# Index bits of a weight look-up: bitwise ands on VectorE in place of folds on ScalarE and comparisons on GpSimd

## The diff under test

The four bits of an index are taken by VectorE, each with a bitwise and (8, 4, 2, 1) of the lowest byte of the int32 index, read with a step of 4 bytes, written as uint8. ScalarE's 36 folds and GpSimd's 48 comparisons are dropped. The leaves read the low bit as uint8 in place of bfloat16. The index has two buffers, so that the next chunk is loaded while one is decoded. The ands of a chunk stand at its slots 2, 4, 6 and 7 (`TAKEN_AT`). The table is no longer reordered.

```diff
-    def fold(self, act, c, k):
-        ...
-        self.nc.scalar.activation(self.folded[k], of, ACT.Abs, bias=self.fold_bias[:, k:k + 1]).then_inc(self.fold_ready, 1)
...
-        self.nc.scalar.activation(self.leaf(c, v), self.low_bit[:, c % 2], ACT.Identity, scale=self.steps[:, v:v + 1],
+        self.nc.scalar.activation(self.leaf(c, v), self.bit[:, c % 2, 3], ACT.Identity, scale=self.steps[:, v:v + 1],
...
     def vector(self, dve, due):
         for c, v in due:
+            if c < len(self.chunks) and v in self.TAKEN_AT:
+                self.take_bit(dve, c, self.TAKEN_AT.index(v))
             c, v = divmod(8 * c + v - self.LAG, 8)
...
-    def compare(self, pool, c, k):
+    def take_bit(self, dve, c, k):
         if k == 0:
-            pool.wait_ge(self.loaded, 16 * (c + 1))
+            dve.wait_ge(self.loaded[c % 2], 16 * (c // 2 + 1))
             if c >= 2:
-                pool.wait_ge(self.merged, 7 * (c - 1))
-        else:
-            pool.wait_ge(self.fold_ready, 3 * c + k)
+                dve.wait_ge(self.merged, 7 * (c - 1))
         if k == 3 and c >= 2:
-            pool.wait_ge(self.leaf_ready, 8 * (c - 1))
-        of = self.index if k == 0 else self.folded[k - 1]
-        to = self.low_bit[:, c % 2] if k == 3 else self.bit[:, c % 2, k]
-        pool.tensor_scalar(to, of, self.THRESHOLDS[k], None, ALU.is_ge).then_inc(self.compared, 1)
+            dve.wait_ge(self.leaf_ready, 8 * (c - 1))
+        dve.tensor_scalar(self.bit[:, c % 2, k], self.value[c % 2], self.BITS[k], None, ALU.bitwise_and).then_inc(self.taken, 1)
     def load(self, pool, c):
         if c < len(self.chunks):
-            if c > 0:
-                pool.wait_ge(self.fold_ready, 3 * (c - 1) + 1)
-                pool.wait_ge(self.compared, 4 * (c - 1) + 1)
-            pool.dma_start(self.index, self.chunks[c][0]).then_inc(self.loaded, 16)
+            if c >= 2:
+                pool.wait_ge(self.taken, 4 * (c - 1))
+            pool.dma_start(self.index[c % 2], self.chunks[c][0]).then_inc(self.loaded[c % 2], 16)
```

More of the change, by code:

```diff
@@ L470 @@
     CHUNK, LEAVES, MERGES, LAG = 384, 8, 7, 2
-    FOLDS = (-7.5, -4.0, -2.0)
-    THRESHOLDS = (8.0, 4.0, 2.0, 1.0)
+    BITS = (8, 4, 2, 1)
+    TAKEN_AT = (2, 4, 6, 7)
     MERGES_AFTER = {1: (0,), 3: (1, 2), 5: (3,), 7: (4, 5, 6)}
[L475 to L485, removed]
     def __init__(self, m, name, lut, lut_loaded, chunks):
@@ L490, in __init__ @@
         self.buffers = m.sb(f"{name}_buffers", [P, 8, C])
-        self.index = self.buffers[:, 0].bitcast(I32)
-        self.folded = [self.buffers[:, 1, 0:C // 2].bitcast(BF16), self.buffers[:, 1, C // 2:].bitcast(BF16), m.sb(f"{name}_folded", [P, C], BF16)[:]]
+        self.index = [self.buffers[:, n].bitcast(I32) for n in range(2)]
+        self.value = [self.buffers[:, n].bitcast(U8).rearrange("p (c byte) -> p c byte", byte=4)[:, :, 0] for n in range(2)]
         self.x0 = [self.buffers[:, 2], self.buffers[:, 3]]
@@ L495, in __init__ @@
         self.y = [self.buffers[:, 6], self.buffers[:, 7]]
-        self.low_bit = m.sb(f"{name}_low_bit", [P, 2, C], BF16)
-        self.bit = m.sb(f"{name}_bit", [P, 2, 3, C], U8)
+        self.bit = m.sb(f"{name}_bit", [P, 2, 4, C], U8)
         self.steps = m.sb(f"{name}_steps", [P, self.LEAVES])
-        self.fold_bias = m.sb(f"{name}_fold_bias", [P, 3])
-        self.set_up, self.loaded, self.stored = m.sem(f"{name}_set_up"), m.sem(f"{name}_loaded"), [m.sem(f"{name}_stored{i}") for i in range(2)]
-        self.fold_ready, self.compared = m.sem(f"{name}_fold_ready"), m.sem(f"{name}_compared")
+        self.set_up, self.loaded, self.stored = m.sem(f"{name}_set_up"), [m.sem(f"{name}_loaded{i}") for i in range(2)], [m.sem(f"{name}_stored{i}") for i in range(2)]
+        self.taken = m.sem(f"{name}_taken")
         self.leaf_ready, self.merged = m.sem(f"{name}_leaf_ready"), m.sem(f"{name}_merged")
@@ L514, in leaf @@
         return (self.x0[c % 2], self.y[0], self.xa, self.y[1], self.xb, self.y[0], self.xa, self.y[1])[v]
-    def fold(self, act, c, k):
[L518 to L521, removed]
-        else:
-            act.wait_ge(self.fold_ready, 3 * c + k)
-        if c > 0:
-            act.wait_ge(self.compared, 4 * (c - 1) + k + 2)
-        of = self.index if k == 0 else self.folded[k - 1]
-        self.nc.scalar.activation(self.folded[k], of, ACT.Abs, bias=self.fold_bias[:, k:k + 1]).then_inc(self.fold_ready, 1)
     def write_leaf(self, act, c, v):
         if v == 0:
-            act.wait_ge(self.compared, 4 * (c + 1))
+            if c == 0:
+                act.wait_ge(self.set_up, 1)
+            act.wait_ge(self.taken, 4 * (c + 1))
             if c >= 2:
@@ L547, in scalar @@
                 self.write_leaf(act, c - 1, v)
-            if c < len(self.chunks) and v in (0, 2, 4):
-                self.fold(act, c, v // 2)
     def merge(self, dve, c, k):
@@ L561, in merge @@
         if k == 0:
-            dve.wait_ge(self.compared, 4 * (c + 1))
+            dve.wait_ge(self.taken, 4 * (c + 1))
         dve.copy_predicated(to, self.bit[:, c % 2, 3 - bit], of).then_inc(self.merged, 1)
@@ L600, in gpsimd @@
                 pool.tensor_tensor(self.steps[:], pairs[:, :, 1], pairs[:, :, 0], ALU.subtract).then_inc(self.set_up, 1)
[L601 to L605, removed]
+            if c < len(self.chunks) and v == 1:
                 self.load(pool, c + 1)
@@ L3029, in layout @@
     a["a3_rope"] = rope_by_token(rope_dims, *halves)
-    a["f3_lut"] = on_every_partition(i["L3_ffn_lut"][LookedUpWeights.order()])
+    a["f3_lut"] = on_every_partition(i["L3_ffn_lut"])
     pad = PADDED[3] - FFN_HIDDEN[3]
```

## The program it belongs to

```python
w_gate = L3_ffn_lut[L3_ffn_gate_idx]     # values 0..15, int32
w_up   = L3_ffn_lut[L3_ffn_up_idx]
w_down = L3_ffn_lut[L3_ffn_down_idx]
y = (silu(x @ w_gate.T) * (x @ w_up.T)) @ w_down.T
```

## Baseline

| | |
|---|---|
| time, median of 3 (range) | 591.35 us (591.25 to 592.1) |
| the profiled execution, its time | 594.87 us |
| the profiled execution, its span (slowest core) | 593.1 us |
| busy: PE, VectorE, ScalarE, GpSimd | 483.9, 436.6, 295.6, 174.5 us |
| chain that ended last: PE, VectorE, ScalarE, GpSimd | 49%, 28%, 9%, 2% |
| L584, GpSimd: comparisons, x48 | median 1.17 us each |
| L528, ScalarE: folds, x36 | median 0.60 us each |
| L541, ScalarE: leaves, x96 | 66.0 us, mean 0.704 us |
| L563, VectorE: predicated copies, x84 | 66.4 us, mean 0.790 us; median 0.595, longest 5.146 us |

### Its profile

One profiled execution on the slowest core, in us unless ns is written; L12 is line 12 of the kernel. 1 busy time (PEld: TensorE's weight loads), 2 busy tenths in 40 slices (PEclk: granted clock), 3 DMA queues, 4 the chain that ended last, 5 costly groups with the idle time before them and its releaser, 6 DMA issues.

```text
span 593.1 us, 9242 instructions; the slowest of 8 cores (583.5 to 593.1 us)
## 1 busy us (share of the span) xinstructions
PE 483.9 (82%) x3418; PEld 412.3 (70%) x3418; DVE 436.6 (74%) x783; ACT 295.6 (50%) x535; POOL 174.5 (29%) x167
## 2 busy tenths in 40 slices
PE   2797999989699987687678759798488778998894
PEld 2786999879588986565468647687477645555793
DVE  3685889998656778998937876799857776664543
ACT  2462655546245865599946721000035356676531
POOL 0121203595500373633511159137002310000101
PEclk9998999989799998879888996999699899999998
DMA  8478321000001220112102110010001100200001
GB/s 236 150 190 229 107 77 54 2 14 15 27 1 31 71 86 13 62 63 64 62 14 68 41 67 1 27 55 27 1 4 43 55 8 20 80 1 1 1 2 36
DMA packets 12428, 31.23 MB, mean 53 GB/s; under 512 B 2400, under 2 KB 4832, under 8 KB 12000
## 3 DMA queue, kind: packets, MB, share of 16 engines
q1 hardware_dynamic: 10560, 25.27, 14.6%
q0 software_dynamic: 1536, 4.72, 2.2%
q10 hardware_dynamic: 288, 0.66, 0.4%
HBM read 27.75 MB, written 2.88 MB: 52 GB/s over the span
## 4 chain that ended last, share of the span: by engine, by line
PE 49%; DVE 28%; ACT 9%; issue 8%; DMA 3%; POOL 2%; DVEq 0%; POOLq 0%; SPq 0%; ACTq 0%
PE banks L849 9%; DVE all_lut_buffers L563 5%; PE banks L867 4%; PE banks L2335 4%; PE banks L2366 3%; PE banks L2252 3%; ACT a_probs L1535 3%; PE banks L1450 3%; PE banks L2313 2%; PE banks L1422 2%; PE banks L1833 2%; PE banks L1398 2%; PE banks L1371 2%; DVE a_big L1998 2%; DVE all_shared L1953 2%
## 5 line engine op out<-in xcount | busy, mean ns | idle before, releaser
L584 POOL TENSOR_SCALAR all_lut_bit<-all_lut_buffers 128x384 uint8<-128x384 bf16 (+1 forms) x36 | 43.5, 1208 | 110.3 <-DVE all_lut_buffers L563 75.1
L541 ACT ACTIVATE all_lut_buffers<-all_lut_low_bit,all_lut,all_lut_steps 128x384 f32<-128x384 bf16 x96 | 66.0, 704 | 6.7 <-DVE all_lut_buffers L563 6.7
L563 DVE COPY_PREDICATED all_lut_buffers<-all_lut_bit,all_lut_buffers 128x384 f32<-128x384 uint8 x84 | 66.4, 790 | 2.7 <-ACT all_lut_buffers L541 1.5
L709 POOL TENSOR_TENSOR all_rstd<-all_mean_var,all_eps 128x2 f32<-128x2 f32 x16 | 3.3, 208 | 200.8 <-DVE all_mean_var L699 195.8
L1535 ACT ACTIVATE a_probs<-banks 128x1024 f32<-128x1024 f32 (+1 forms) x48 | 45.8, 956 | 16.0 <-PE banks L1422 12.5
L1618 DVE TENSOR_REDUCE a_q_pad<-banks 128x4 f32<-128x1024 f32 x32 | 38.7, 1222 | 13.8 <-PE banks L1398 13.7
L849 PE MATMUL banks<-all_xT,f_act 128*128 128x256 f32 x280 | 45.6, 295 | 2.5 <-DVE all_xT L759 2.5
L849 PE MATMUL banks<-all_xT,f_mul 128*128 128x256 f32 x280 | 43.6, 287 | 0.0
L849 PEld LDWEIGHTS banks<-all_xT,f_act 128*128 128x128 f32 x280 | 38.6, 196 | 3.8 <-DVE all_xT L759 3.6
L1398 PE MATMUL banks<-a_kT,a_qT 128*128 128x512 f32 x96 | 36.0, 448 | 6.4 <-DVE a_q_pad L1616 5.7
L849 PEld LDWEIGHTS banks<-all_xT,f_mul 128*128 128x128 f32 x280 | 38.6, 195 | 0.0
(11 more groups left out here) (230 smaller groups left out, 1236.9 us busy)
## 6 DMA issues: line engine op xcount, KB each, us to landing
all_shared<-in_a_q SPq DMA_DIRECT2D x4, 512.0 KB, 10.6
a__26112_54<-in_a_out SPq DMA_DIRECT2D x3, 512.0 KB, 12.0
all_shared<-in_f_act SPq DMA_DIRECT2D x1, 1024.0 KB, 7.4
all_shared<-in_f_mul SPq DMA_DIRECT2D x1, 1024.0 KB, 10.1
all_shared<-in_f_down SPq DMA_DIRECT2D x1, 1024.0 KB, 13.1
a__26112_54<-in_f_act SPq DMA_DIRECT2D x2, 512.0 KB, 9.4
a__26112_54<-in_f_mul SPq DMA_DIRECT2D x2, 512.0 KB, 7.7
a__26112_54<-in_f_down SPq DMA_DIRECT2D x2, 512.0 KB, 4.1
```

Of the source, the lines that this page charges most:

```text
L541: self.nc.scalar.activation(self.leaf(c, v), self.low_bit[:, c % 2], ACT.Identity, scale=self.steps[:, v:v + 1], bias=self.lut[:, 2 * v:2 ...
L563: dve.copy_predicated(to, self.bit[:, c % 2, 3 - bit], of).then_inc(self.merged, 1)
L584: pool.tensor_scalar(to, of, self.THRESHOLDS[k], None, ALU.is_ge).then_inc(self.compared, 1)
```

## Timing with the edit

Change in run time: +0.82%.

| | before | after |
|---|---|---|
| time, median of 5 | 592.1 us | 596.48 us |
| ratio, after to before (95% interval) | | 1.0082 (1.0051 to 1.0114) |
| profiled execution: span of the slowest core | 593.1 us | 597.1 us |
| busy on that core: PE, VectorE, ScalarE, GpSimd | 483.9, 436.6, 295.6, 174.5 us | 482.0, 446.8, 278.8, 116.3 us |

The account below looks back on a forecast made before the run. TensorE and VectorE were taken to share the limit, VectorE leading in attention 1. 4 us on the path plus 1 us in the networks less 3 us given back made +2 us, 593.4 us, range 588.0 to 598.0.

Parts of the forecast that it names:

- TensorE and VectorE share the limit in attention 0, VectorE leads in attention 1: Attention 0: TensorE busy 110.59 of 122 us, VectorE 97.08; attention 1: VectorE 67.86 of 80, ScalarE 63.84, TensorE 58.56.
- An and takes 0.45 to 0.55 us, 24 us in all: VectorE's 48 added operations, priced from nearest shapes: about 9 us in each attention, 6 us in the two networks.
- the double rate: Rival: byte operations take some 0.3 us, VectorE gains no net work, kernel ends at 588.5 us; chance of faster 0.28.
- Collisions with GpSimd leave 4 to 5 us to gain in attention 0; the two long waits stay as they are: Attention 0's 24 predicated copies: 27.98 us against 14.3 at the median; some 9 us of excess, in two copies, stays.
- TensorE hides nearly all in attention 0: In attention 0 VectorE's net extra work of about +4 us was to vanish nearly all behind TensorE.
- +4 us on the path in attention 1, 3 us given back by the relief of ScalarE and GpSimd: Attention 1: 4 us of VectorE's net +7 costs time; 3 us return through ScalarE 8 us lighter and waits gone.

## Afterwards

### Why the total was near though three of its steps were wrong

The main cause of the measured outcome (ratio 1.0082, 1.0051 to 1.0114, 4.9 us): with GpSimd's comparisons gone, its long `tensor_tensor`s (the pairings for network 0's folded weights) stood elsewhere in attention 0 (the first at 104.1 us in place of 107.8, the fourth at 127.3 in place of 137.7), held up VectorE's copies and ands, and through them TensorE. Attention 0 lost 4.4 us: 1.1 ahead of the pairings, which is less than the cores differ among themselves; 2.4 where the first pairing, which a waiting comparison had held back before, now ran into three copies (4.24 us in place of 1.85); and 0.9 behind it. With the pairings cut to two columns, the kernel with the change and the one without took 580.38 and 581.32 us: the cost of the change was gone, with all 48 new operations in place. In attention 1 the change cost nothing on balance, as the 4.3 us that the new operations took equalled the 4.4 us that the lighter GpSimd and ScalarE gave. So the same 4.9 us can be told in two ways: by place, nearly all of it was lost in attention 0, and most of that to the pairings; by part of the change, with the 48 ands alone left out the kernel took 591.56 us (ratio 0.9989, 0.9971 to 1.0007), as fast as before.

Step by step:

- **TensorE and VectorE share the limit in attention 0, VectorE leads in attention 1.** This held in the main. In attention 1 leaving the new operations out shortened the stretch by 4.3 us, so VectorE's work is on the path there; but it is not alone, since the relief of the other two engines shortened it as much.
- **An and takes 0.45 to 0.55 us, 24 us in all.** Mis-sized: the median was 0.35 us, so 16.8 us of work (48 x 0.35). I had priced it from reductions, 418 ns for 256 elements and 683 for 512, which is 1.04 ns an element over a fixed 0.15 us; with the same fixed part, an estimate, the and took 0.52 ns an element. The Trainium skill, in "VectorE: DVE Perf Modes", section "Mode 2×_2P — use both read ports for one tensor", says that a single-source operation from SBUF to SBUF may stream one tensor through both read ports, two results a cycle; the halved time for an element agrees. I had written the double rate down as the way in which the kernel gets faster. It came true and the kernel got slower.
- **Collisions with GpSimd leave 4 to 5 us to gain in attention 0; the two long waits stay as they are.** This is the step that failed. The time that look-up instructions spent over their medians there did not fall by 4 to 5 us but rose by 2.8, from 13.7 to 16.5 us. I counted collisions by GpSimd's work, and took the comparisons for nothing but a source of them. They also set when the pairings ran. Before, one that waited 13.1 us for VectorE held the first pairing back to 107.8 us, behind three copies; one stood behind the second pairing; and another waited 7 us for VectorE and held the fourth back to 137.7 us. Without them the first began at 104.1 us, on top of the three copies, and the second to fourth ran in a row from 116.7 to 132.4 us, where one VectorE instruction stood 8.2 us. Leaving out all 48 ands, with the comparisons and folds still gone, kept 3.1 of the 3.4 us lost around these pairings, and moving the caught and away only handed the wait (8.7 us with its work) to the next copies.
- **TensorE hides nearly all in attention 0.** It did not. From the last row maximum ahead of the three copies to the end of attention 0 it was idle 14.2 us in place of 10.5: 2.6 us in place of 0.2 up to the first layer norm, and 11.6 in place of 10.3 behind it. For the row maximum that queued behind the caught operation alone it sat idle 6.0 us (3.0 at that place before), and then ran at a granted clock of 0.52 and 0.80 for two windows of 5 us, the first nearly at its level of 1.2 GHz; before, it fell to 0.70 for one such window.
- **+4 us on the path in attention 1, 3 us given back by the relief of ScalarE and GpSimd.** The signs held and the sizes were near: the ands cost 4.3 us there, the relief gave 4.4 us (79.2 us before, 74.8 without ands, 79.0 with them). Their sum was 0, not +1.

That the forecast of 593.4 us (588 to 598) came near 596.48 us was luck in part: what I took to be the loss, VectorE's work in attention 1, cancelled out, while a loss that I had not forecast, in attention 0, stood in its place.

What the wait is made of: the Trainium skill, in "SBUF — State Buffer", section "Who interferes with whom", says that VectorE in a two-port mode, or with two inputs in SBUF against a GpSimd instruction that reads SBUF, contends with GpSimd for a port pair, and that "the other fully blocks". The traces agree for the byte operation and for the copy; the reductions out of PSUM kept 0.68 us beside the pairings. But the same section has the pair held for one instruction, and here VectorE stood through more than two: its wait from 119.17 us on went over the rest of one pairing instruction, two small ones and both of the next pairing, until a gap of about 0.15 us at 127.2. The measurement decides. It is no rule either that VectorE waits for a gap: the copy of 128.84 us went on at 129.6, between the two instructions of the fourth pairing, which follow each other without one. What decides between the two is not shown.

What stays open: no run holds back the first pairing alone, so its 2.4 us are shown by the traces (on all eight cores) and by the kernels with short pairings, in which the three copies take 1.85 us, and from the row maximum ahead of them to the first layer norm 7.5 us go by, against 10.4 with long pairings. Giving GpSimd back one comparison behind the second pairing and one wait ahead of the fourth shortened the second half of attention 0 from 73.2 to 72.4 us (72.2 before) and left the first pairing as it was; the total stayed at 596.6 us (ratio 1.0059, 1.0035 to 1.0083). Putting all 48 comparisons back as idle work, which waits for nobody, made it worse (75.0 us in that half, 606.33 us).

### What to carry to other kernels

Before work is taken off an engine, read what stands around it in that engine's queue: a short instruction between long ones, or one that waits, can be what keeps the long ones apart. Where VectorE and GpSimd can block each other, price a change by which VectorE instructions the long GpSimd ones will now meet and by who waits behind VectorE, not by the sum of GpSimd's work. Take marks on the engine whose work is on the path: a mark on an engine that is late for its own reasons moves a loss to the wrong stretch, as GpSimd's did here by 3.4 us. And the longest wait in a trace need not be the dearest: of what the 8.2 us cost at first, 5.2 us, all but 0.9 came back. Moving the one instruction that was caught did not help; shortening the long instructions did: without them the kernel before was 11.1 us faster (581.32 against 592.42) and the changed one 16.1 us (580.38 against 596.48).

### What the runs showed of the hardware

- VectorE's wait for GpSimd is not bounded by one GpSimd instruction: 8.2 us against instructions of 2.3 to 2.4 us. Yet it can end between two of them without a gap, as at 129.6 us in the changed kernel.
- A VectorE `tensor_scalar` with a bitwise and from uint8 with a step of 4 bytes to uint8 took 0.35 us for 128x384, and 0.297 at the shortest.
- Where a GpSimd `tensor_scalar` of 128x384 bfloat16 followed a pairing without a gap, a waiting VectorE instruction went on: the copy of 117.25 us at about 121.5 in the kernel before, and with idle comparisons at that place the operation that had stood 8.2 us stood 3.4 and 2.5 us. That it is this kind of instruction which lets VectorE through is not shown.
